# Attention with random features: the angle matmuls of a head pair, one head on rows 0-63 and the other on rows 64-127 of TensorE's array

### What does this kernel compute?

```python
def _phi(x, rf, m):
    norms_sq = jnp.sum(x * x, axis=-1, keepdims=True)
    proj = jnp.einsum('bhtd,md->bhtm', x, rf)          # the "angles"
    scale = jnp.exp(-norms_sq * 0.5) / math.sqrt(m)
    return jnp.concatenate([jnp.cos(proj), jnp.sin(proj)], axis=-1) * scale
...
Qf = _phi(Q, rf, m)
Kf = _phi(K, rf, m)
KV = jnp.einsum('bhnd,bhnv->bhdv', Kf, V)
QKV = jnp.einsum('bhnd,bhdv->bhnv', Qf, KV)
K_sum = jnp.sum(Kf, axis=2)
Z = jnp.maximum(jnp.einsum('bhnd,bhd->bhn', Qf, K_sum)[..., None], 1e-06)
out = (QKV / Z).transpose(0, 2, 1, 3).reshape(B, T, D)
return out @ wo.T
```

### What was edited?

The angle matmuls no longer use all 128 rows. Each takes the 64 rows of one head, with a tile position of its own, and the two heads alternate, each writing its own bank. For the keys, the two banks of a pair of tiles now hold one head each with two tiles of 256 columns side by side, so six matmuls of 512 columns become twelve of 256. For the queries, the number of matmuls and their columns stay. The units are issued two at a time, the order of units becomes chunk, half of the directions, head, and the places of the angle groups and of `output` among the pieces of the plans move. The sum over keys takes the head of the unit at hand in two tiles instead of two heads of one tile.

```diff
--- before.py
+++ after.py
@@ -678,7 +678,7 @@
 
         def units():
 
-            return [(c, h, m) for c in range(3) for h in range(2) for m in range(2)]
+            return [(c, h, m) for c in range(3) for m in range(2) for h in range(2)]
 
         @block.sync
         def _(sp):
@@ -1053,17 +1053,25 @@
             with pe.Fori(0, JP) as j:
 
                 pe.wait_ge(s_lo[1], j * 3 + 3)
-                def k_angles(t):
-                    free_fea(j, UNIT[t])
+                def k_angles(pair):
+
+                    free_fea(j, UNIT[2 * pair])
+                    free_fea(j, UNIT[2 * pair + 1])
                     for a, (pk, pr) in enumerate(PASSES):
-                        ins = nc.tensor.matmul(fea[UNIT[t] % 3][0:TR, :], kt[:, pk, t * TR:(t + 1) * TR],
-                                               bd[:, pr, :], start=(a == 0), stop=(a == 2))
-                    ins.then_inc(s_fea, 1)
+                        for i in range(2):
+                            t = 2 * pair + i
+                            for h in range(2):
+                                rows = slice(DH * h, DH * h + DH)
+                                ins = nc.tensor.matmul(fea[UNIT[2 * pair + h] % 3][0:TR, i * M:(i + 1) * M],
+                                                       kt[rows, pk, t * TR:(t + 1) * TR],
+                                                       bd[rows, pr, h * M:(h + 1) * M],
+                                                       start=(a == 0 and i == 0), stop=(a == 2),
+                                                       tile_position=(DH * h, 0), skip_group_check=True)
+                                if a == 2 and i == 1:
+                                    ins.then_inc(s_fea, 1)
 
                 k_angles(0)
                 for t in range(NT + 2):
-                    if t + 1 < NT:
-                        k_angles(t + 1)
                     if t >= 2:
                         s = t - 2
                         if s == 0:
@@ -1071,25 +1079,32 @@
                             pe.wait_ge(s_vl, j * 3 + 3)
                             pe.wait_ge(s_norm, j * 6 + 6)
                         pe.wait_ge(s_kl, j * NT + s + 1)
-                        for h in range(2):
+                        for i in range(2):
                             for a, (pv, pk) in enumerate(((vh, kh), (vh, kl), (vl, kh))):
-                                ins = nc.tensor.matmul(acc[h][0:DV, :], pv[:, s, h, :],
-                                                       pk[s % 2][:, :, h * M:(h + 1) * M],
-                                                       start=(s == 0 and a == 0), stop=(s == NT - 1 and a == 2))
+                                ins = nc.tensor.matmul(acc[s % 2][0:DV, :], pv[:, s - s % 2 + i, s % 2, :],
+                                                       pk[s % 2][:, :, i * M:(i + 1) * M],
+                                                       start=(s < 2 and i == 0 and a == 0),
+                                                       stop=(s >= NT - 2 and i == 1 and a == 2))
                         ins.then_inc(s_kv, 1)
                     for piece in K_PLAN[t]:
                         do(j, piece)
-
-                def angles(c, h):
+                    if t % 2 == 0 and t + 2 < NT:
+                        k_angles(t // 2 + 1)
+
+                def angles(c, m):
                     o, size = chunk(c)
-                    for m in range(2):
-                        n = NT + 4 * c + 2 * h + m
-                        free_fea(j, UNIT[n])
-                        for a, (pr, pq) in enumerate(PASSES):
-                            ins = nc.tensor.matmul(fea[UNIT[n] % 3][:, 0:size],
-                                                   bd[:, pr, h * M + m * P:h * M + m * P + P], qt[:, pq, o:o + size],
-                                                   start=(a == 0), stop=(a == 2))
-                        ins.then_inc(s_fea, 1)
+                    n = NT + 4 * c + 2 * m
+                    free_fea(j, UNIT[n])
+                    free_fea(j, UNIT[n + 1])
+                    for a, (pr, pq) in enumerate(PASSES):
+                        for h in range(2):
+                            rows = slice(DH * h, DH * h + DH)
+                            ins = nc.tensor.matmul(fea[UNIT[n + h] % 3][:, 0:size],
+                                                   bd[rows, pr, h * M + m * P:h * M + m * P + P],
+                                                   qt[rows, pq, o:o + size],
+                                                   start=(a == 0), stop=(a == 2), tile_position=(DH * h, 0))
+                            if a == 2:
+                                ins.then_inc(s_fea, 1)
 
                 def output(c, h):
                     nt = CH[c][1]
@@ -1097,7 +1112,7 @@
                         pe.wait_ge(s_kve, j + 1)
                     else:
                         pe.wait_ge(s_norm, j * 6 + 6 + 2 * (c - 1) + h + 1)
-                    pe.wait_ge(s_sc, j * NU + NT + 4 * c + 2 * h + 4)
+                    pe.wait_ge(s_sc, j * NU + NT + 4 * c + 6)
                     for i in range(nt):
                         for f in range(NF):
                             ins = nc.tensor.matmul(acc[h][0:TR, i * DV:(i + 1) * DV], qf[:, h, f, i * TR:(i + 1) * TR],
@@ -1107,12 +1122,14 @@
 
                 pe.wait_ge(s_lo[0], j * 3 + 6)
                 for i in range(8):
-                    if i >= 2:
-                        output(i // 2 - 1, i % 2)
                     if i < 6:
                         angles(i // 2, i % 2)
+                    if i >= 2 and i % 2 == 1:
+                        output(i // 2 - 1, 1)
                     for piece in Q_PLAN[i]:
                         do(j, piece)
+                    if i >= 2 and i % 2 == 0:
+                        output(i // 2 - 1, 0)
                     if i == 0:
 
                         pe.wait_ge(s_kvc, j + 1)
```

### What did one profiled run look like?

The page is one execution under the profiler, slowest core; times in us unless marked ns, Lnnn a source line. Parts: engine busy times, 40 slices in busy tenths (PEclk is TensorE's granted clock), DMA queues, the critical chain, the costliest instruction groups (busy, mean ns, idle before and its releaser), DMA issues. The chain is left out here.

```text
span 1750.9 us, 29843 instructions
## 1 busy us (share of the span) xinstructions
PE 1471.4 (84%) x9990; PEld 1205.4 (69%) x9991; DVE 1007.9 (58%) x2005; ACT 744.6 (43%) x1181; POOL 144.8 (8%) x250
## 2 busy tenths in 40 slices
PE   1887978759999999999999999999567972799994
PEld 1676766547887968788696877969545862666662
DVE  5776767545547384564737557373515658355553
ACT  2323232244556455555655556465300006345553
POOL 3343433300000000000000000000100000000000
PEclk9999999979999999999999999999877995899996
DMA  4212122250000000000000000000433434112221
GB/s 130 78 59 87 58 73 71 64 198 1 25 27 24 0 27 24 27 24 27 24 0 27 24 27 24 7 32 12 161 136 113 122 111 186 64 65 75 75 75 47
DMA packets 50915, 106.34 MB, mean 61 GB/s; under 512 B 15489, under 2 KB 29739, under 8 KB 50884
## 3 DMA queue, kind: packets, MB, share of 16 engines
q1 hardware_dynamic: 50884, 105.95, 18.5%
HBM read 73.85 MB, written 32.09 MB: 61 GB/s over the span
## 5 line engine op out<-in xcount | busy, mean ns | idle before, releaser
L1021 PE MATMUL a_psg<-a_x,a_wt 128*128 128x500 f32 (+1 forms) x1872 | 398.8, 364 | 14.0 <-DVE a_x L886 11.8
L1021 PEld LDWEIGHTS a_psg<-a_x,a_wt 128*128 128x128 f32 x1872 | 321.4, 195 | 72.5 <-issue 16.9
L897 DVE SCALAR_TENSOR_TENSOR a_r<-a_u,a_psf 125x512 f32<-125x512 f32 (+2 forms) x176 | 110.6, 628 | 183.8 <-ACT a_u L783 183.4
L379 DVE TENSOR_SCALAR n_ohs<-n_iotas,n_edget 125x1256 bf16<-125x1256 int16 x236 | 130.8, 554 | 66.6 <-issue 52.2
L783 ACT ACTIVATE a_u<-a_psf,a_cround 125x512 f32<-125x512 f32 (+2 forms) x176 | 112.9, 646 | 121.3 <-PE a_psf L1089 104.8
L1103 PEld LDWEIGHTS a_psa<-a_kv,a_qf 128*125 128x125 f32 x1280 | 145.3, 189 | 2.0
L1103 PE MATMUL a_psa<-a_kv,a_qf 128*125 128x65 f32 x1280 | 145.1, 271 | 0.0
L472 PE MATMUL n_psa<-n_ohd,n_ohs 125*128 125x75 bf16 x2320 | 108.4, 209 | 37.0 <-DVE n_ohd L382 33.6
L472 PEld LDWEIGHTS n_psa<-n_ohd,n_ohs 125*128 125x128 bf16 x2320 | 96.4, 105 | 43.9 <-DVE n_ohd L382 41.7
L1372 PE MATMUL o_pst<-o_wt,o_oh 128*125 128x512 f32 x480 | 118.0, 406 | 3.9 <-DVE o_oh L1291 3.9
L282 ACT ACTIVATE n_sums<-n_psa 125x375 f32<-125x375 f32 x100 | 43.0, 482 | 180.0 <-PE n_psa L478 176.8
(11 more groups left out here) (274 smaller groups left out, 2375.1 us busy)
## 6 DMA issues: line engine op xcount, KB each, us to landing
f_araw<-at_scr SPq DMA_DIRECT2D x12, 610.4 KB
at_scr<-n_at SPq DMA_DIRECT2D x50, 122.1 KB
n_xin<-in_x_dram SPq DMA_DIRECT2D x12, 500.0 KB
o_of<-o_scr SPq DMA_DIRECT2D x12, 500.0 KB, 11.7
o_x<-in_x_dram SPq DMA_DIRECT2D x12, 500.0 KB
f_xin<-x_scr SPq DMA_DIRECT2D x12, 500.0 KB
a_wraw<-in_L_mix_wk_dram SPq DMA_DIRECT2D x10, 512.0 KB, 3.6
a_wraw<-in_L_mix_wv_dram SPq DMA_DIRECT2D x10, 512.0 KB, 3.5
```

The costliest lines, as they stand in the source:

```text
L379: nc.vector.tensor_scalar(oh_s[par][:, h, :], iota_s[:, :], edge_t[:, 0, bass.ds(c, 1)], None, ALU.is_equal)
L897: nc.vector.scalar_tensor_tensor(out=r, in0=u, scalar=ROUND, in1=fea[UNIT[n] % 3][0:rows, 0:size], op0=ALU.subtract, op1=ALU.subtract).the ...
L1021: ins = nc.tensor.matmul(bank[:, 0:size], wt[:, m, pw, k, :], xa[:, px, k, o:o + size], start=(n == 0), stop=(n == MM - 1))
```

### What were the times without the change?

| | before |
|---|---|
| time, median of 3 runs | 1753.68 us (1752.07 to 1754.65) |
| span of the profiled execution | 1750.9 us |
| PE busy | 1471.4 us (84%), 9990 matmuls |
| PEld busy | 1205.4 us (69%) |
| DVE busy | 1007.9 us (58%) |
| ACT busy | 744.6 us (43%) |
| the head-pair loop, 8 iterations | 535 to 1222 us, 85.9 us each |
| PE busy in that stretch | 660.98 of 687.00 us, granted clock 0.98 |

### What was predicted before the run?

TensorE was taken to bound the head-pair loop; 3.1 us (queries) + 1.5 (keys) - 1.4 (switching) = 3.2 us an iteration, 26 us over eight, giving 1728 us, range 1706 to 1760 us.

### What happened to the run time?

The edit cost 2.2% of the run time.

| | before | after |
|---|---|---|
| time, median (4 runs each) | 1752.88 us (1751.14 to 1754.65) | 1790.31 us (1787.21 to 1794.53) |
| ratio to before | | 1.0219, 95% interval 1.0202 to 1.0235 |
| span of the profiled execution | 1750.9 us | 1792.4 us |
| mean granted TensorE clock | 0.926 | 0.904 |
| head-pair loop, mean period | 103.5 us | 108.4 us |

One entry of the table ahead of the prediction was misread: the loop doesn't run from 535 to 1222 us with 85.9 us an iteration, but from about 412 to 1240 us with 103.5 us (the transpose of the last two tiles of values recurs at 1032.60 and at 1135.66 us). The sums per iteration, multiplied by eight, don't depend on it. The two windows of the earlier trace rows likewise leave out parts of an iteration: the whole keys' half is 43.69 us long with TensorE busy 39.79 us, the whole queries' half 58.78 us.

A forecast was written before the change was run, and what follows sets the result against it.

The forecast's parts named there:

- the reordering of outputs and units should cost nothing: Head-pair loop: the new places of outputs and order of units were forecast to add 0 us.
- the row halves run together and pay: Angle matmuls: the change pays only if both row halves run at the same time; net 3.2 us an iteration.
- 3.1 us for the queries: Queries' half, per iteration: halving four wide angle groups gives 2.9 us, the narrow ones 0.2 us.
- The strongest way that I named to the slow side: Halves do not overlap, or each of 22 switches costs a drain and exposed load: 1771 us; slower had 0.18.
- The cost of switching: Array drains between full-height and half-height matmuls, 22 an iteration, under 0.1 us each beyond overlap: about 1.4 us.
- The gain in the keys' half: Keys' angle matmuls: between no gain and 0.7 us per pair of tiles, five pairs; counted as 1.5 us an iteration.
- VectorE would take over as the limit: Keys' half: VectorE becomes the limit as TensorE gets faster, so only 1.5 us an iteration was counted.

### Why was the prediction wrong?

I forecast 1728 us, a gain of 26 us; the kernel took 1790.31 us, a loss of 37.

**The main cause: the new order makes TensorE wait 1.65 us once an iteration, and behind the wait about 10 us run at half clock, which costs another 5 us.** In the kernel before, each `output` (the product of the query features with the summed keys and values, 32 matmuls of 65 columns for a chunk of 500 nodes) stood at the start of a step. The change puts the first head's output matmuls at the end of a step. VectorE's program still scales that output before it takes the remainder of the step's second group of angles, so it idles 9.86 us, the remainder comes late, and the next angle matmuls find their bank (`a_psf`) not yet free. TensorE's granted clock over the 22.5 us around it is 0.77, and 32 matmuls of 65 columns take 6.48 us instead of 3.60. With the remainder put ahead of the scaling, and nothing else changed, the kernel took 1738.08 us: this one wait with what follows it costs 52 us. With the wait left in and filled by seven matmuls whose result nobody reads, it took 1748.88 us: 41 of the 52 us are the clock's, the rest is the wait (8 x 1.65 = 13 us). With every angle matmul on all 128 rows in the changed order the wait and the half clock stayed (1795.99 us), so the row halves don't bring them. The Trainium skill, "TensorE: Matmul & The Clock Gate", section "What's actually happening", says that the throttled state is the default and that activity releases it; the filled wait agrees (granted clock 1.00 there).

The table has the mean period over seven iterations of one profiled execution each, and an estimate of what half clock costs in it (length times 1 minus the granted clock, summed over the keys' and queries' halves; good to some 0.3 us):

| kernel | period, us | lost to half clock | the rest |
|---|---|---|---|
| before | 103.5 | 2.3 | 101.2 |
| changed | 108.4 | 7.0 | 101.5 |
| changed, both remainders ahead of the scaling | 102.0 | 1.8 | 100.2 |
| changed, wait filled with unread matmuls | 103.3 | 1.3 | 102.0 |
| changed, all angle matmuls on 128 rows | 109.4 | 5.4 | 104.0 |
| both remainders ahead, all angle matmuls on 128 rows | 105.4 | 3.3 | 102.1 |

Against the kernel before, 4.7 of the 4.9 us more per iteration are clock. The wait of 1.65 us itself is about paid for by what the row halves save.

**The step that failed** was "the reordering of outputs and units should cost nothing, since ScalarE and VectorE have slack". They have slack: VectorE is busy 25 of 62 us in the queries' half of the changed kernel. But slack of an engine doesn't help an instruction that stands in line behind one that waits for TensorE. The order on VectorE and the list of who frees the `a_psf` banks showed it before any run: of the twelve groups of angles (units 0 to 11) in a queries' half, unit 11 needs the bank of unit 9, whose remainder stands behind the scaling `scaled(1, 0)`, and that waits for the output at the end of the step. I followed only the banks of neighbouring units and left out that the node norms take a place in the rotation. The prediction also took the granted clock as constant, and nowhere priced what a wait does to it.

**That the row halves run together and pay was right; their size was set too high.** I counted 3.1 us for the queries and 1.5 for the keys, less 1.4 for switching: 3.2 us an iteration, 26 us. With the late remainder mended, the kernel took 1738.08 us with row halves and 1768.58 us with full-height matmuls in the same order: 30 us. That this is close to 26 is partly luck. In the table the two differ by 1.9 us an iteration, 15 us, at equal clock; the other half is granted clock, of which the forecast said nothing. In the changed order, wait and all, the halves are worth 6 us (1795.99 against 1790.31 us), hardly more than single runs differ by, and at equal clock 2.5 us an iteration, 20 us. So it is 15 to 20 us at equal clock, and the clock adds to it or takes from it with the order. In the queries' half, six matmuls of 500 columns take 0.88 us, where I had halved 1.44 to 0.72: four such groups save 2.2 us and not 2.9. The strongest way that I named to the slow side, halves that do not overlap, didn't happen.

**The cost of switching was set somewhat too low.** I put under 0.1 us on each of 22 switches between full-height and half-height matmuls, 1.4 us an iteration. Between the full-height and the half-height kernel in one order, eight weight transposes ahead of an angle group went from 0.80 to 0.97 us and twelve products between two groups from 2.75 to 2.94 us; other neighbouring pieces grew by 0.05 to 0.12 us, and some not at all. Added up these are some 1.8 us an iteration, an estimate. The Trainium skill, "TensorEngine Tiling (Array Packing)", section "Key Properties", says that a change of tiling mode drains TensorE; these rows fit that, though they show only the longer pieces and not the drain itself.

**The gain in the keys' half didn't come.** I counted 1.5 us an iteration there. A pair of tiles does take 0.90 us where it took 1.40, 2.5 us an iteration for five pairs, but the keys' half changed alone left the kernel at 1754.70 us, 3 us above before. Half of what TensorE saves goes into its waits for VectorE's low features, 38 us over all iterations instead of 28 (30.5 us with full-height matmuls in the new order); the switches take part of the rest. I had said that VectorE would take over as the limit, and counted a gain all the same. This also eats what the halves bring: with the wait mended the change is worth 13 us against the kernel before (1738.08 against 1751.44 us), half of the 26 us that I forecast.

**Open:** a wait of this length doesn't always bring half clock. In the kernel with both remainders ahead of the scaling the keys' half has waits of about 1.7, 1.2 and 2.1 us in each iteration, and its granted clock is 1.00 in three of seven iterations and 0.96 to 0.98 in the others. The costly wait has 32 matmuls of 65 columns ahead of it, and behind it six narrow angle matmuls and 32 more; whether such matmuls are needed for the half clock isn't shown. Next to each other without the wait they don't bring it. Moving one of these outputs away to test that made new waits (1821.06 us) and couldn't tell.

### What carries over to other kernels?

When pieces move in one engine's order, go through the order of every other engine and the rotation of the buffers: look for an instruction that others need and that now stands behind one waiting for the moved piece. Price a wait on TensorE at more than its length; here 1.65 us cost 6.5 us. Compare two kernels at equal clock before crediting a saving to one edit. Row halves are worth their share only where TensorE, and not the engine that consumes its results, sets the pace, and every change between full and half height costs something on both sides.

### What did the runs show of the hardware that was not expected?

- A wait of 1.65 us was followed by about 5 us lost at half clock, and useless matmuls in the wait made the kernel 41 us faster.
- Two row halves, each with its own weight load, ran twelve matmuls of 256 columns in 0.90 us; twelve of full height took 1.41 to 1.53 us. The loads did not bind at 75 ns a matmul.
- A change between full-height and half-height matmuls showed as up to 0.19 us on the neighbouring group.
